# Expert chunks in two transfers, an earlier tanh in layer 0, and the last chunk's cast one step sooner

## The diff under test

A chunk comes in two transfers, gate with up and then down, each with a semaphore of its own. The first is issued when the low gate and up parts of the buffer's last occupant are done, the second when its low down part is. ScalarE's cast of the down part waits for the second. In the start of SyncE's order the halves are interleaved with attention weights. In layer 0 the tanh of a step stands ahead of the casts of that step. In layer 1 the gate and up cast of the last chunk is in step 8 and not in step 9; GpSimd's subtraction goes with it, and in step 8 the cast is no longer ahead of the tanh but behind the copies.

```diff
-SPLITS = ((1, 4, 7, 10, 13, 16), (1, 2, 3, 5, 6, 7, 9))
+SPLITS = ((1, 4, 7, 10, 13, 16), (1, 2, 3, 5, 6, 7, 8))
...
+        d_in = [sem(f"d_in{i}") for i in range(RAW_F)]
...
-            def ff(n):
-
+            def experts(n):
+                return t["ff0"][n] if n < CHUNKS[0] else t["ff1"][n - CHUNKS[0]]
+
+            def ff_gate_up(n):
+                m = n - RAW_F
+                if m >= 0:
+                    sp.wait_ge(sem("f_lo"), m + 1)
+                if m == 0:
+                    sp.wait_ge(sem("up_lo"), 1)
+                sp.dma_start(f_raw[:, n % RAW_F, 0:DOWN], experts(n)[:, 0:DOWN]).then_inc(f_in[n % RAW_F], 16)
+
+            def ff_down(n):
                 m = n - RAW_F
                 if m >= 0:
                     sp.wait_ge(sem("d_lo"), m + 1)
-                if m == 0:
-                    sp.wait_ge(sem("up_lo"), 1)
-                src = t["ff0"][n] if n < CHUNKS[0] else t["ff1"][n - CHUNKS[0]]
-                sp.dma_start(f_raw[:, n % RAW_F, :], src).then_inc(f_in[n % RAW_F], 16)
+                sp.dma_start(f_raw[:, n % RAW_F, DOWN:W_FF], experts(n)[:, DOWN:W_FF]).then_inc(d_in[n % RAW_F], 16)
+
+            def ff(n):
+                ff_gate_up(n)
+                ff_down(n)
...
-            ff(0)
+            ff_gate_up(0)
             att(6)
-            ff(1)
+            ff_down(0)
+            ff_gate_up(1)
             att(7)
+            ff_down(1)
             sp.dma_start(b13[:], t["b13"]).then_inc(s_b13, 16)
+            att(8)
             ff(2)
-            att(8)
+            ff_gate_up(3)
             att(9)
-            ff(3)
+            ff_down(3)
...
+                act.wait_ge(d_in[n % RAW_F], 16 * (n // RAW_F + 1))
                 nc.scalar.activation(f_hi[:, n % 2, DOWN:W_FF], f_raw[:, n % RAW_F, DOWN:W_FF], ACT.Copy)\
                     .then_inc(sem("d_hi"), 1)
...
+                if s in GATES[0]:
+                    tanh(0, GATES[0].index(s))
                 if s in SPLITS[0]:
                     for half in (0, 1):
                         ff_high(1 + SPLITS[0].index(s), half)
-                if s in GATES[0]:
-                    tanh(0, GATES[0].index(s))
```

## The program it belongs to

```python
for layer in (0, 1):
    xn = layernorm(x)
    s = attention(xn)          # layer 0: 16 heads of 128; layer 1: 32 query heads of 64, 8 KV heads, RoPE, sinks
    g = silu(experts(xn))      # layer 0: 8 experts, top 2; layer 1: 16 experts, top 6; each with a shared pair
    x = x + s * g
# one expert: silu(xn @ W1.T) * (xn @ W3.T) @ W2.T, hidden size 176, weighted by the router
```

## Where the time went without the edit

| | |
|---|---|
| time, median of 3 (range) | 229.97 us (229.07 to 230.74) |
| profiled execution, own time | 230.25 us |
| its span, slowest core (core 7) | 228.4 us |
| spans of the 8 cores | 226.1, 226.1, 226.4, 227.1, 226.3, 225.9, 227.3, 228.4 us |
| granted TensorE clock of the 8 cores | 1.000, 1.000, 0.995, 0.992, 0.992, 0.998, 0.992, 0.985 |
| busy: TensorE, ScalarE, GpSimd, VectorE | 213.2, 151.0, 157.6, 142.7 us |
| chunk transfers | 14 of 1,088 KB, median 6.5 us from issue to landing |

### One profiled run, no edit

The page is one execution under the profiler, slowest core; times in us unless marked ns, Lnnn a source line. Parts: engine busy times, 40 slices in busy tenths (PEclk is TensorE's granted clock), DMA queues, the critical chain, the costliest instruction groups (busy, mean ns, idle before and its releaser), DMA issues. The chain is left out here.

```text
span 228.4 us, 4632 instructions; the slowest of 8 cores (225.9 to 228.4 us)
## 1 busy us (share of the span) xinstructions
PE 213.2 (93%) x1547; PEld 194.2 (85%) x1547; DVE 142.7 (62%) x428; ACT 151.0 (66%) x363; POOL 157.6 (69%) x225
## 2 busy tenths in 40 slices
PE   6799989999999999999998998889999999998992
PEld 2589879998999999999994886779899899997991
DVE  2667757777646364554746598994887777463233
ACT  6578695769588595759485625679729769658311
POOL 8047489499919979816989875679968899932800
PEclk9999999999999999999999999979999999999799
DMA  5989949314187867452039650500532014410000
GB/s 127 290 242 297 329 182 299 119 56 155 52 254 232 316 193 279 136 202 95 0 98 270 246 197 0 197 0 3 189 120 85 0 41 158 149 50 0 0 3 23
DMA packets 6831, 32.46 MB, mean 142 GB/s; under 512 B 1159, under 2 KB 1816, under 8 KB 5016
## 3 DMA queue, kind: packets, MB, share of 16 engines
q1 hardware_dynamic: 6808, 32.17, 42.9%
HBM read 31.98 MB, written 0.13 MB: 141 GB/s over the span
## 5 line engine op out<-in xcount | busy, mean ns | idle before, releaser
L331 POOL TENSOR_TENSOR f_lo<-f_raw,f_hi 128x256 fp32r<-128x256 f32 (+2 forms) x117 | 83.8, 720 | 31.4 <-ACT f_hi L874 20.0
L331 POOL TENSOR_TENSOR a_lo<-a_raw,a_hi 128x256 fp32r<-128x256 f32 x52 | 38.6, 742 | 8.7 <-ACT a_hi L853 5.3
L431 PE MATMUL ps<-f_hi,xt_hi 128*128 128x352 f32 x72 | 24.0, 334 | 0.1
L433 PE MATMUL ps<-f_hi,xt_lo 128*128 128x352 f32 x72 | 23.7, 329 | 0.0
L432 PE MATMUL ps<-f_lo,xt_hi 128*128 128x352 f32 x72 | 23.6, 328 | 0.0
L1202 DVE SCALAR_TENSOR_TENSOR sil<-th,ps 128x352 f32<-128x352 f32 x19 | 9.9, 520 | 19.8 <-ACT th L836 19.8
L874 ACT ACTIVATE f_hi<-f_raw 128x704 fp32r<-128x704 f32 x26 | 19.3, 803 | 0.0
L431 PE MATMUL ps<-a_hi,xt_hi 128*128 128x256 f32 (+1 forms) x56 | 17.6, 314 | 1.6 <-DVE qt_lo L1396 1.1
L1301 DVE CUSTOM_DVE_ANT_0 ps<-ps,first 128x128 f32<-128x128 f32 (+1 forms) x32 | 10.9, 381 | 11.9 <-PE ps L568 11.9
L1012 ACT ACTIVATE prb<-ps,negmax 128x256 f32<-128x256 f32 x32 | 14.8, 477 | 4.5 <-DVE negmax L1420 4.5
L1104 DVE TENSOR_TENSOR ht_lo<-ps,ht_hi 120x384 fp32r<-120x384 f32 x19 | 10.5, 555 | 11.5 <-ACT ht_hi L842 11.5
(11 more groups left out here) (188 smaller groups left out, 699.8 us busy)
## 6 DMA issues: line engine op xcount, KB each, us to landing
f_raw<-in_ff SPq DMA_DIRECT2D x14, 1088.0 KB, 6.5
a_raw<-in_att SPq DMA_DIRECT2D x12, 768.0 KB, 7.6
a_raw<-in_q SPq DMA_DIRECT2D x4, 512.0 KB, 6.7
w_out<-in_att SPq DMA_DIRECT2D x4, 512.0 KB, 9.5
bqkv<-in_bqkv SPq DMA_DIRECT2D x3, 512.0 KB
xs<-in_x SPq DMA_DIRECT2D x2, 256.0 KB, 6.5
first<-in_first SPq DMA_DIRECT2D x1, 312.0 KB, 7.9
rope<-in_rope SPq DMA_DIRECT2D x1, 256.0 KB
```

The source lines that it names most:

```text
L331: last = nc.gpsimd.tensor_tensor(lo[:, c], raw[:, c], hi[:, c], ALU.subtract)
L431: nc.tensor.matmul(dst, l_hi, r_hi, start=start, stop=False)
L433: return nc.tensor.matmul(dst, l_lo, r_hi, start=False, stop=stop)
```

## A guess before measuring

TensorE was taken as busy without a gap from 60 to 115 us, with ScalarE's order deciding near the end. 1.03 + 0.35 + 0.8 + 0.5 = 2.7 us, from 229.97 to 227.3 us, range 225.6 to 229.6.

## Timing with the edit

Run time went down by 0.76%.

| | before | after |
|---|---|---|
| time, median of 20 (range) | 230.59 us (229.07 to 231.78) | 228.64 us (227.19 to 229.88) |
| ratio, 95% interval | | 0.9924 (0.9905 to 0.9943) |
| profiled execution: own time, longest span | 230.25, 228.4 us (core 7) | 228.53, 226.7 us (core 0) |
| spans of the other cores | 225.9 to 227.3 us | 224.1 to 225.9 us |

The ratio is 1.75 us (0.0076 of 230.59), with 1.3 to 2.2 us as its interval; the two medians by themselves differ by 1.95 us. Both medians come from the same series of 20 runs each; the median of the first three runs of before was 0.6 us lower. The forecast was 2.7 us. The ratios here and in the experiments are not quotients of the medians (0.9915 here), and they leave out two executions far slower than the rest, one of 246.16 us of the kernel before and one of 252.45 us with the cast put back.

The account below looks back on a forecast made before the run.

Parts of the forecast that it names:

- The end of the sum: Layer 1's last steps: casting the last chunk one step sooner removes two TensorE waits, 1.03 and 0.35 us.
- the 1.03 us wait for the copy: Near the end, TensorE waits for ScalarE's second copy of transposed probabilities; the copy comes about 1.4 us earlier, removing all 1.03.
- a second one of 0.35 us for the last chunk's low part: One step after the copy wait, TensorE waits for the last chunk's low part; the earlier cast removes all 0.35 us.
- the term of 0.8 us for the earlier tanh in layer 0: Layer 0: tanh ahead of the casts shortens TensorE's waits for hidden pieces, 0.9 and 0.4 us; 0.8 of 1.3 counted.
- The clock term: After the gap near the end, a clock dip costs 1.7 us on two of five cores; 0.5 us counted as gained.
- the transfers in halves bring nothing by themselves: Chunk transfers: halves bring data sooner, but no cast that TensorE waits for waits for a transfer; nothing counted.
- room for the moved cast: Halves let the last chunk's gate and up part, issued about 2 us before 195.4 us, land near 200 in time.
- the larger chance, 0.53: Whole kernel: chance 0.53 of faster by over 1%, against 0.42 for within 1% and 0.05 for slower.

## Review

### Why the prediction was right, and which term was too large

**The main cause is the place of the last chunk's cast in ScalarE's order.** With the moved cast alone, one transfer for each chunk and the old tanh order, the kernel took 229.75 us beside 231.43, a ratio of 0.9910 (0.9872 to 0.9948); the full change measured 0.9924 (0.9905 to 0.9943); with the cast put back into its old step and all else changed the ratio was 1.0026 (0.9995 to 1.0056). The cast's 1.48 us stood between the exponentials and a copy of the transposed probabilities that TensorE waited 1.02 us for. The edit moves the cast in two ways at once: one step sooner, and within its step from a place ahead of the tanh and that copy to one behind them. No run separates the two. An estimate from the rows of core 1 of before: left in its old step but behind the tanh and the copy, which took from 207.85 to 208.67 us, the cast would come 0.8 us later; GpSimd had stood idle 5.29 us for it, so the low part, for which TensorE already waited 0.73 us, would come 0.8 us later too, and nothing would be gained. By this estimate the earlier step is needed, and not only the place within it.

**The end of the sum was right as a sum, 1.38 us forecast and about 1.4 us measured, and partly by luck, for its two terms erred in opposite directions.** The forecast took away the 1.03 us wait for the copy and a second one of 0.35 us for the last chunk's low part. On undisturbed cores the stretch around the first wait went from 9.57 to 8.40 us (1.17), and the rest to the end from 12.44 to 12.19 us (0.25). Of these 0.25 us, 0.11 belong to the first wait as well: the products right behind it hold TensorE 1.73 us where they held it 1.84. So the first wait was worth about 1.3 us. The second is 0.73 us long at full clock, and the forecast's 0.35 us was read on a core that was already at the low clock. It was worth only 0.12 us, because a wait of 0.61 us for the low hidden part lies right behind: TensorE waits for the last of several operands, and removing one shows the next.

**The step that failed is the term of 0.8 us for the earlier tanh in layer 0.** The prediction said that tanh ahead of the casts shortens the two waits for hidden pieces and counted 0.8 of their 1.3 us. Measured with all else equal it is worth 0.03 us on an undisturbed core with the kernel of before around it (197.75 to 197.72 us) and 0.16 us inside the full change (196.39 to 196.23), with up to 0.1 us between undisturbed cores of one kernel. The 0.4 us wait near 53 us did go, and the stretch around it fell by 0.61 us. Two things gave most of it back. In the first step the 0.91 us wait for the hidden piece became a 1.18 us wait for the low hidden part made from the same piece, because ScalarE's copy of it still stood behind casts of 1.5, 1.1 and 0.6 us; the stretch grew by about 0.15 us. And near 70 us the tanh, now at the head of ScalarE's queue, waited 0.95 us for its product in time that the casts had used; the copy of the next hidden piece came that much later, and the stretch grew by 0.35 us. The forecast looked only at what the tanh would be ahead of and not at what it would itself wait for. The Trainium skill, in "Perfetto Trace Analysis", section "Tensor Engine Instruction (MATMUL, LD_WEIGHTS)", calls ScalarE and VectorE "strict FIFO"; the trace agrees: the copy behind the waiting tanh came 0.9 us later.

**The clock term, 0.5 us, had the right sign.** With the cast in its old step, 8 of 24 profiled cores (the kernel before, the cast put back, the tanh alone) show a mean granted clock of 0.83 between 210 and 220 us, and of the 24 cores of the three kernels with the moved cast none does. The other 16 of the first 24 have the same 1.0 us wait and keep the full clock in this window, so the dip comes with the wait on some cores only. On core 7 of before TensorE stood 1.03 us until 210.45 us, and a few us later its matmuls of 352 columns start 0.29 us apart, then 0.16 us again, which is the level of 1.2 GHz and then that of 2.4. Its timeline:

```profile
214.78 0.49 PE L431 MATMUL ps<-f_hi,xt_hi 128*128 128x352 f32 x1
215.07 0.49 PE L432 MATMUL ps<-f_lo,xt_hi 128*128 128x352 f32 x1
...
216.36 0.33 PE L431 MATMUL ps<-f_hi,xt_hi 128*128 128x352 f32 x1
216.53 0.32 PE L432 MATMUL ps<-f_lo,xt_hi 128*128 128x352 f32 x1
```

From group 5 to the last matmul core 7 took 22.82 us and core 1, with full clock, 22.01, so a dip costs 0.8 us where it falls on the slowest core. The Trainium skill, in "TensorE: Matmul & The Clock Gate", section "What's actually happening", names these two levels, and the trace agrees on both. The measured 1.75 us less 1.4 us for the end and 0.1 us for layer 0 leaves some 0.25 us for this term, but the interval of 1.3 to 2.2 us is too wide to call it measured.

**That the transfers in halves bring nothing by themselves was right, as far as the runs show.** No stretch of the kernel from layer 0's first scores on changes with them. What they do to the start is not separated, and no run has them alone. What they were forecast to be good for, room for the moved cast, was hardly needed: a whole chunk, issued as late as before, was there within 0.2 us of the cast's turn on six cores of eight, and a cast that waited 0.94 us for it cost 0.3 us. With the halves the first one is issued 7.4 us ahead of the cast, and no core's cast waited.

**The chances.** The sum of 2.7 us put the change just beyond 1%, and the larger chance, 0.53, went to a gain of over 1%, which did not come; 1.4 us at the end, about 0.1 us in layer 0 and what the clock gives come to 1.5 to 2 us, and the ratio's whole interval lies within 1%. The forecast time of 227.3 us was 1.3 us below the measured 228.64: 0.6 us of this is that it started from the median of three runs of the kernel before, and the rest is, in the main, the tanh's term.

### What to carry to other kernels

On an engine that takes its work in order, an operation moved to the front brings its own wait along, and what it is moved ahead of runs in that time no more: before moving it, compare when its input is ready with when its turn comes. When a wait on the critical engine is to be taken away, look for the operand that comes next after the one it waited for; here 0.73 us of wait were worth 0.12. A cast of a weight that is already loaded is best put in the step where its engine has room, not in the last one that still meets its use.

### What the runs showed of the hardware

- On cores 0 to 3 of the full change's profiled execution the granted clock is 0.81 from 20 to 32 us, on cores 4 to 7 it is 1.00. Windows of core 3 of after:

```profile
16.00:20.00 4.00, 4.00 (x34) 4.00 (x33) 3.96 (x9) 3.50 (x7) 2.82 (x3) 0.89 0.98 347
20.00:24.00 4.00, 3.36 (x24) 2.76 (x23) 3.90 (x7) 2.57 (x6) 2.99 (x4) 0.81 0.90 264
...
28.00:32.00 4.00, 4.00 (x28) 3.85 (x28) 2.03 (x7) 3.29 (x10) 3.71 (x5) 0.81 1.02 306
```

  The Trainium skill, in "TensorE: Matmul & The Clock Gate", section "Seeing it yourself", describes a current limit that takes a whole die to 13/16 of the clock; the trace agrees with 0.81 on four cores of one die alike. It cost little: from head 0 to head 5 core 1 took 28.81 us and core 5, on the other die, 28.39. By 36 us the full clock was back, and it stayed through 60 to 115 us, of which TensorE on core 3 was busy for 54.93 us. This was not one odd execution: in 14 of the full change's 20 executions the mean granted clock of cores 0 to 3 was under 0.99, and that of cores 4 to 7 in one. In the series with the cast put back, whose code up to 40 us is the same, it was so for cores 0 to 3 in 1 of 10, and in the kernel before beside it in 4 of 20. No clocks are on record for the kernel before beside the full change's 20, save its one profile, which has full clock there. Whether the chip or the change sets it off stays open, and so does whether the full change's time contains some 0.4 us of it that the kernel before does not have.
- A wait does not always bring the clock down. Near 150 us TensorE stands 1.7 to 1.8 us for a hidden piece on every core of all six kernels, and the granted clock falls behind it on 12 of the 48 profiled cores, to a mean of 0.83 to 0.86 from 150 to 160 us.
- The start is what spreads the cores. The scores of head 0 begin at 23.2 us on core 0 and at 26.5 us on core 2 of the moved cast alone, and the 3.3 us stay to the end (spans of 224.4 and 227.7 us at a mean clock of 0.998 and 0.999). GpSimd waits 6.12 us for its first piece of query weights on core 0 and 8.85 us on core 2. The slowest core of a run is often one with a late start, so a gain on every core shows in the time only with many runs.
